# A recommendation tower on one core: scratch by quarters, stores in two parts, and another order of Gram steps, copies and turns

## The edit

The scratch tensor is laid out by quarter, so that the rows of a quarter's array lie one behind the other. A tile's stores are cut in two parts, the first 26 fields and the other 13, each issued when its own gathers have landed (twelve DMAs instead of eight), and the stores of tile t+1 are issued before the loads of the last quarter of tile t, where before they came after them. The semaphores of the gathers are split by part, those of the stores by tile parity. The first step loads its arrays in the order in which they are used. Context loads and result stores move from SyncE's queue to ScalarE's. Gram steps are issued after chunks 3 and 5 instead of 4 and 6, the second dense layer after chunk 4, and VectorE turns the hidden layer after chunk 3 instead of 2. ScalarE holds the next step's first array after the first Gram copy and its second after the second Gram copy, each one place later than before.

```diff
--- before.py
+++ after.py
@@ -46,17 +46,25 @@
 ROWS = [FIELDS * len(o) for o in OFFSETS]
 XROWS = FIELDS + max(max(o) for o in OFFSETS)
 
+PARTS = ((0, 26), (26, 13))
+
+STORES = (((0, 0, 26), (FIELDS, 0, XROWS - FIELDS)), ((26, 26, 13),))
+STORED = 16 * sum(len(s) for s in STORES)
+
 
 PRODUCTS = ((0, 3, 4), (0, None, 5), (0, 1, 1), (1, 3, 6), (1, 2, 2), (2, 0, 0), (2, 3, 3))
 CHUNKS = len(PRODUCTS)
 REST = 1
 BUFFERS = ARRAYS + 3
 CHUNK_INTO = {into: c for c, (_, _, into) in enumerate(PRODUCTS)}
+FIRST_ORDER = (0, 3, 1, 2)
 LOAD_ORDER = (1, 2, 0, 3)
+STORE_AHEAD = 3
 HELD = 3
 
-HIDDEN_TURN_AT = 2
-GRAM_AT = {4: (0, 1), 6: (2,)}
+HIDDEN_TURN_AT = 3
+GRAM_AT = {3: (0, 1), 5: (2,)}
+TOP2_AT = 4
 
 
 def product_rows(c):
@@ -85,7 +93,7 @@
                 tower(r, "top1")
             if n and c in GRAM_AT:
                 order.extend(("gram", n - 1, b) for b in GRAM_AT[c])
-            if r is not None and c == 5:
+            if r is not None and c == TOP2_AT:
                 tower(r, "top2")
             if r is not None and c == 6:
                 tower(r, "y")
@@ -125,7 +133,7 @@
         ids_sb = [sb(f"ids_sb{p}", [TILE, FIELDS], I32) for p in range(2)]
         x_rows = [sb(f"x_rows{p}", [TILE, FIELDS * DIM]) for p in range(2)]
 
-        x_fields = [nc.dram_tensor(f"x_fields{t}", (XROWS, TILE * DIM), F32, kind="Internal").ap()
+        x_fields = [nc.dram_tensor(f"x_fields{t}", (QUARTERS, XROWS, QCOLS), F32, kind="Internal").ap()
                     for t in range(TILES)]
 
         pairs = [[sb(f"{'array' if m < ARRAYS else 'pairs'}{m}_{s}", [ROWS[0], QCOLS]) for m in range(BUFFERS)]
@@ -150,8 +158,8 @@
 
         consts = sem("consts_loaded")
         ids_loaded = [sem(f"ids_loaded{p}") for p in range(2)]
-        gathered = [sem(f"gathered{p}") for p in range(2)]
-        stored = [sem(f"quarter{q}_stored") for q in range(QUARTERS)]
+        gathered = [[sem(f"gathered{p}_part{k}") for k in range(len(PARTS))] for p in range(2)]
+        stored = [[sem(f"x_stored{p}_{q}") for q in range(QUARTERS)] for p in range(2)]
         loaded = [[sem(f"array{m}_{s}_loaded") for m in range(ARRAYS)] for s in range(2)]
         ctx_loaded = sem("ctx_loaded")
         cleared = sem("buffers_cleared")
@@ -183,51 +191,40 @@
             def load_ids(t):
                 sp.dma_start(ids_sb[t % 2][:], ids[t * TILE:(t + 1) * TILE, :]).then_inc(ids_loaded[t % 2], 16)
 
-            def load_ctx(r):
-                sp.dma_start(z1_ctx[HID:, :], dense_t[:, r * PAIR:(r + 1) * PAIR]).then_inc(ctx_loaded, 16)
-
-            def store_x(t, q):
-
-                rows = x_rows[t % 2][q::QUARTERS, :].rearrange("b (f d) -> b f d", d=DIM)
-                cols = slice(q * QCOLS, (q + 1) * QCOLS)
-                to = x_fields[t][:, cols].rearrange("f (b d) -> b f d", d=DIM)
-                for f0, n in ((0, FIELDS), (FIELDS, XROWS - FIELDS)):
-                    sp.dma_start(to[:, f0:f0 + n, :], rows[:, 0:n, :]).then_inc(stored[q], 16)
+            def store_x(t):
+
+                for k, (_, fields) in enumerate(PARTS):
+                    sp.wait_ge(gathered[t % 2][k], 16 * fields * (t // 2 + 1))
+                    for q in range(QUARTERS):
+                        rows = x_rows[t % 2][q::QUARTERS, :].rearrange("b (f d) -> b f d", d=DIM)
+                        to = x_fields[t][q, :, :].rearrange("f (b d) -> b f d", d=DIM)
+                        for row, f, n in STORES[k]:
+                            sp.dma_start(to[:, row:row + n, :], rows[:, f:f + n, :]).then_inc(stored[t % 2][q], 16)
 
             def load_arrays(t, q):
                 n = t * QUARTERS + q
-                sp.wait_ge(stored[q], 32 * (t + 1))
-                for m in LOAD_ORDER:
+                sp.wait_ge(stored[t % 2][q], STORED * (t // 2 + 1))
+                for m in LOAD_ORDER if n else FIRST_ORDER:
                     if n >= 2:
                         sp.wait_ge(summed, CHUNKS * (n - 2) + CHUNK_INTO[m] + 1)
                     for s, offset in enumerate(OFFSETS[m]):
                         sp.dma_start(pairs[n % 2][m][s * FIELDS:(s + 1) * FIELDS, :],
-                                     x_fields[t][offset:offset + FIELDS, q * QCOLS:(q + 1) * QCOLS])\
+                                     x_fields[t][q, offset:offset + FIELDS, :])\
                           .then_inc(loaded[n % 2][m], 16)
-
-            def store_y(r):
-                sp.wait_ge(aux_copied, AUX["y", r])
-                sp.dma_start(y[:, r * PAIR:(r + 1) * PAIR], y_sb[:]).then_inc(y_stored, 16)
 
             for t in range(2):
                 load_ids(t)
             for dst, src in CONSTS:
                 sp.dma_start(dst, src).then_inc(consts, 16)
-            load_ctx(0)
+            store_x(0)
+            load_ids(2)
             for t in range(TILES):
-                sp.wait_ge(gathered[t % 2], 16 * FIELDS * (t // 2 + 1))
                 for q in range(QUARTERS):
-                    store_x(t, q)
-                if t + 2 < TILES:
-                    load_ids(t + 2)
-                for q in range(QUARTERS):
+                    if q == STORE_AHEAD and t + 1 < TILES:
+                        store_x(t + 1)
+                        if t + 3 < TILES:
+                            load_ids(t + 3)
                     load_arrays(t, q)
-                    r = ends_round(t * QUARTERS + q - 2)
-                    if r is not None:
-                        sp.wait_ge(aux_copied, AUX["top1", r, 1])
-                        load_ctx(r + 1)
-                        store_y(r)
-            store_y(ROUNDS - 1)
             sp.wait_ge(y_stored, 16 * ROUNDS)
 
         @block.gpsimd
@@ -237,20 +234,21 @@
                 if t >= 2:
                     pool.wait_ge(x_turned, t - 1)
                     for q in range(QUARTERS):
-                        pool.wait_ge(stored[q], 32 * (t - 1))
+                        pool.wait_ge(stored[p][q], STORED * (t // 2))
                 pool.wait_ge(ids_loaded[p], 16 * (t // 2 + 1))
                 for f in range(FIELDS):
                     pool.indirect_dma_start(
                         out=x_rows[p][:, f * DIM:(f + 1) * DIM], out_offset=None,
                         in_=tables[f], in_offset=bass.IndirectOffsetOnAxis(ap=ids_sb[p][:, f:f + 1], axis=0),
-                    ).then_inc(gathered[p], 16)
+                    ).then_inc(gathered[p][int(f >= PARTS[1][0])], 16)
 
         @block.vector
         def _(dve):
             def turn_x(t):
 
                 p = t % 2
-                dve.wait_ge(gathered[p], 16 * FIELDS * (t // 2 + 1))
+                for k, (_, fields) in enumerate(PARTS):
+                    dve.wait_ge(gathered[p][k], 16 * fields * (t // 2 + 1))
                 if t >= 2:
                     dve.wait_ge(aux_ready, AUX["gram", (t - 1) * QUARTERS - 1, LAST_GRAM])
                 nc.vector.transpose(
@@ -295,8 +293,7 @@
                 nc.vector.tensor_tensor(z1_ctx[0:HID, :], z1_ctx[0:HID, :], z1_odd[:], ALU.add)\
                   .then_inc(z1_summed, 1)
 
-            for p in range(2):
-                nc.vector.memset(hx[p][:, :, HID + FIELDS:2 * HID], 0.0).then_inc(cleared, 1)
+            nc.vector.memset(hx[0][:, :, HID + FIELDS:2 * HID], 0.0).then_inc(cleared, 1)
             nc.vector.memset(x_diag[:].rearrange("p l a g f -> p (l a g f)"), 0.0).then_inc(cleared, 1)
             for s in range(2):
                 nc.vector.memset(pairs[s][PRODUCTS[REST][2]][0:SHIFTED, :], 0.0).then_inc(cleared, 1)
@@ -320,6 +317,9 @@
             def copy(out, in_):
                 return nc.scalar.activation(out, in_, ACT.Copy)
 
+            def load_ctx(r):
+                act.dma_start(z1_ctx[HID:, :], dense_t[:, r * PAIR:(r + 1) * PAIR]).then_inc(ctx_loaded, 16)
+
             def hold(n, m):
 
                 act.wait_ge(loaded[n % 2][m], 16 * len(OFFSETS[m]) * (n // 2 + 1))
@@ -361,6 +361,8 @@
                 last.then_inc(aux_copied, 1)
 
             def take_z(r):
+                if r == 0:
+                    act.wait_ge(consts, 16 * len(CONSTS))
                 bank = aux_bank(("z1", r))
                 copy(z1_ctx[0:HID, :], bank[0:HID, 0:PAIR])
                 copy(z1_odd[:], bank[HID:2 * HID, 0:PAIR]).then_inc(aux_copied, 1)
@@ -376,6 +378,8 @@
             def take_top1(r):
                 for h in range(2):
                     relu(top1, aux_bank(("top1", r, h)), 2 * h, bias1)
+                if r + 1 < ROUNDS:
+                    load_ctx(r + 1)
 
             def take_top2(r):
                 relu(top2, aux_bank(("top2", r)), 0, bias2)
@@ -385,9 +389,13 @@
                     act.wait_ge(y_stored, 16 * r)
                 bank = aux_bank(("y", r))
                 copy(y_sb[:], bank[0:1, 0:PAIR]).then_inc(aux_copied, 1)
-
+                act.wait_ge(aux_copied, AUX["y", r])
+                act.dma_start(y[:, r * PAIR:(r + 1) * PAIR], y_sb[:]).then_inc(y_stored, 16)
+
+            load_ctx(0)
+            act.wait_ge(cleared, 1)
```

(8 more changed lines are left out.)

## The program it belongs to

```python
e = jnp.stack([tbl_0[ids[:, 0]], ..., tbl_38[ids[:, 38]]], axis=1)      # (2048, 39, 32)

def cin_layer(h0, h, W):                                                # W: (39 * Fi, 128)
    Wr = W.reshape(h0.shape[1], h.shape[1], W.shape[1])
    return jnp.einsum('bid,bjd,ijk->bkd', h0, h, Wr)

conv1 = cin_layer(e, e, W1)
hidden1, final1 = conv1[:, :64, :], conv1[:, 64:, :]
conv2 = cin_layer(e, hidden1, W2)
z = jnp.sum(jnp.concatenate([final1, conv2], axis=1), axis=2)           # (2048, 192)
h = jnp.concatenate([z, dense_ctx], axis=1)                             # (2048, 208)
h = jnp.maximum(h @ W_top1 + b_top1, 0.0)
h = jnp.maximum(h @ W_top2 + b_top2, 0.0)
y = h @ W_top3                                                          # (2048, 1)
```

## Where the time went without the edit

| | before |
|---|---|
| time, median of 3 runs | 1024.78 us (1023.43 to 1024.81) |
| the profiled execution's own time | 1020.29 us |
| its span in the trace | 1018.5 us |
| TensorE matmul busy (PE) | 807.1 us, 79% |
| VectorE busy (DVE) | 688.9 us, 68% |
| ScalarE busy (ACT) | 587.5 us, 58% |
| GpSimd busy, the gathers (POOL) | 589.7 us, 58% |
| granted TensorE clock, mean | 0.958 |
| DMA queue of SyncE | 142.00 MB, 56.6% of 16 engines' span |

### Profiler output for the unedited kernel

How to read it: one execution, slowest core, us unless ns; L and a number is a source line. 1 busy time by engine, 2 the same in 40 slices (tenths; PEclk the granted TensorE clock), 3 DMA queues, 4 the chain that set the end, 5 groups by cost and what they waited for, 6 DMA issues and landing times. The chain is left out here.

```text
span 1018.5 us, 22468 instructions
## 1 busy us (share of the span) xinstructions
PE 807.1 (79%) x9120; PEld 493.2 (48%) x9120; DVE 688.9 (68%) x606; ACT 587.5 (58%) x1169; POOL 589.7 (58%) x628
## 2 busy tenths in 40 slices
PE   0008687997879978897879978897869978798888
PEld 0004344563546545574546545474536644474446
DVE  3019697827984689828985688828967498838950
ACT  0015576546764666747764676746755677637761
POOL 6777777777777367762777367762777357100000
PEclk9999999898989989899999999898989999999999
DMA  4078778558883788648783778638884688617600
GB/s 144 13 161 197 158 194 182 141 110 188 186 205 83 155 203 183 172 95 200 183 208 79 165 197 179 171 93 185 185 178 105 135 213 186 185 58 190 172 1 1
DMA packets 187227, 153.70 MB, mean 151 GB/s; under 512 B 145842, under 2 KB 156708, under 8 KB 186996
## 3 DMA queue, kind: packets, MB, share of 16 engines
q1 hardware_dynamic: 167156, 142.00, 56.6%
q0 software_dynamic: 19968, 10.26, 7.6%
HBM read 136.70 MB, written 15.47 MB: 149 GB/s over the span
## 5 line engine op out<-in xcount | busy, mean ns | idle before, releaser
L243 POOL DMA_INDIRECT x_rows<-in_tbl,ids_sb x624 | 589.5, 945 | 281.9 <-issue 186.8
L282 DVE TENSOR_TENSOR array<-held_ps,array 117x1024 f32<-117x1024 f32 x256 | 301.2, 1217 | 158.6 <-ACT held_ps L321 151.9
L442 PE MATMUL hidden_ps<-pairs,w_pair 117*32 117x256 f32 (+1 forms) x3072 | 223.3, 414 | 117.1 <-DVE pairs L282 101.8
L442 PE MATMUL hidden_ps<-array,w_pair 117*32 117x256 f32 x4096 | 275.1, 393 | 40.4 <-DVE array L282 39.2
L321 ACT ACTIVATE held_ps<-array 117x1024 f32<-117x1024 f32 x192 | 195.9, 1021 | 157.1 <-DMA array<-x_fields 101.3
L457 PE MATMUL aux_ps<-x_diag,hx 128*128 128x160 f32 x1024 | 179.7, 320 | 41.4 <-ACT gram_x L321 41.2
L282 DVE TENSOR_TENSOR pairs<-held_ps,array 117x1024 f32<-117x1024 f32 x128 | 153.7, 1201 | 68.4 <-DMA array<-x_fields 68.4
L442 PEld LDWEIGHTS hidden_ps<-pairs,w_pair 117*32 117x32 f32 (+1 forms) x3072 | 93.0, 116 | 219.5 <-issue 101.8
L442 PEld LDWEIGHTS hidden_ps<-array,w_pair 117*32 117x32 f32 x4096 | 122.0, 112 | 154.6 <-DVE array L282 72.0
L457 PEld LDWEIGHTS aux_ps<-x_diag,hx 128*128 128x128 f32 x1024 | 147.7, 195 | 96.2 <-ACT gram_x L321 49.0
L321 ACT ACTIVATE gram_h<-aux_ps 64x240 f32<-64x240 f32 (+1 forms) x384 | 131.0, 341 | 76.6 <-PE aux_ps L457 69.8
(11 more groups left out here) (22 smaller groups left out, 173.3 us busy)
## 6 DMA issues: line engine op xcount, KB each, us to landing
array<-x_fields SPq DMA_DIRECT2D x768, 156.0 KB
x_rows<-in_tbl,ids_sb POOLq DMA_INDIRECT x624
x_fields<-x_rows SPq DMA_DIRECT2D x64, 156.0 KB
x_fields<-x_rows SPq DMA_DIRECT2D x64, 80.0 KB
w_second<-in_w_pairs SPq DMA_DIRECT2D x1, 1280.0 KB
w_final<-in_w_final SPq DMA_DIRECT2D x1, 640.0 KB
wt<-in_w_top SPq DMA_DIRECT2D x1, 512.0 KB
ids_sb<-in_ids SPq DMA_DIRECT2D x16, 19.5 KB
```

Of the source, the lines that this page charges most:

```text
L243: pool.indirect_dma_start(out=x_rows[p][:, f * DIM:(f + 1) * DIM], out_offset=None, in_=tables[f], in_offset=bass.IndirectOffsetOnAxis(ap= ...
L282: nc.vector.tensor_tensor(bufs[into][0:rows, :], factor[0:rows, :], bufs[sbuf_m][0:rows, :], ALU.mult).then_inc(products, 1)
L442: last = nc.tensor.matmul(hidden_ps[n % 2][KTILE * g:KTILE * (g + 1), h * half:(h + 1) * half], w_pair[0:rows, c, h * KTILE:(h + 1) * KTIL ...
```

## Timing with the edit

Slower: a run takes 1.1% more time than it did.

| | before | after |
|---|---|---|
| time, median | 1022.73 us (1020.03 to 1024.81) | 1033.55 us (1030.55 to 1036.60) |
| ratio, 95% interval | | 1.0107 (1.0079 to 1.0135) |
| span in the trace | 1018.5 us | 1034.8 us |
| TensorE busy | 807.1 us | 816.9 us |
| VectorE busy | 688.9 us | 687.2 us |

A forecast was written before the change was run, and what follows sets the result against it. Apart from the start, TensorE and VectorE were taken as nearly balanced, with waits at long steps and tile starts. 1025 us - 35 (stores) + 10 (order) = 1000 us; predicted 998 us, range 955 to 1035, faster 0.72.

The forecast's parts named there:

- 35 us from the stores ahead of the last quarter's loads: Even tiles: the long step between stores and use hides the stores, about 5 us per round, seven rounds, 35 us less.
- the odd tiles at no cost: Odd tiles: the same stall one step earlier, if anything larger with twelve stores for eight; nothing in the sum.
- The order's 10 us: ScalarE's hold of the next first factor behind the first Gram copy: 0.5 us for some 20 unhidden steps, 10 us.
- The start: First tiles: split first store and new load order bring about 9 us, early tiles wait for gathers; nothing counted together.
- The rival that came nearest: Gram wait stretches 48 short steps by 1.2 us, odd tiles' stall grows 2 us: 70 against 35, 1055 us; slower 0.22.

## Afterwards

### Why the prediction was wrong

The forecast was 998 us, 955 to 1035, and most likely faster: 1025 us, less 35 us from the moved stores, plus 10 us for the new order, which makes 1000. The time of 1033.55 us lies just inside the range and on the other side of the time before: 1.0107 times (1.0079 to 1.0135).

**The main cause of the loss is the new place of ScalarE's two holds.** Each stands behind a Gram copy, and the first of these copies waits for TensorE. With those two holds alone put back and everything else of the change kept, the kernel took 1016.39 us, 0.9948 (0.9917 to 0.9980) of the time before; with them moved, 1.0107. The move costs about 1.6%, some 16 us, more than the whole loss of 1.1%. The new order alone, on the kernel before, made it 1045.18 us, 1.0223 times (1.0159 to 1.0288). ScalarE runs its program in order, as the trace shows: at 374.05 us it starts a Gram copy after 1.52 us of waiting, at 375.57 the hold, and VectorE, idle for 1.72 us, its next product at 376.63. The Trainium skill, Perfetto Trace Analysis, in its section on per-engine timelines, calls the execution of ScalarE and VectorE strictly first in, first out; the trace agrees with it in these rows.

**The main cause of the missing gain is that the moved stores won nothing on balance.** With the old order of Gram steps, turns, second dense layer and holds, and the stores, the layout and the queues as changed, the kernel took 1022.18 us, 1.0022 (0.9995 to 1.0050) of the time before, where the prediction had 35 us less.

Point by point:

- *Step that failed: 35 us from the stores ahead of the last quarter's loads.* The prediction gave the even tiles 5 us per round, times seven, without a working. The boundary that it read closes an odd tile, and even there the step of 16.2 us holds only 3.7 us besides the 10.1 us of a step and the 2.4 us of the turn; the even tiles' last step, 15.60 us, holds 3.1. The mechanism came as foretold: the wait at their end is gone, and that step fell to 12.32 us, 3.3 us per round (2.0 us with the old order). The odd tiles took it back.

- *Step that failed: the odd tiles at no cost.* The prediction called their wait the same, if anything larger, since twelve stores are issued for eight, and put nothing into the sum. The step at the tile's end lost 5.0 us (17.43 to 12.44), but that of the third quarter, behind which the loads of the last one are awaited, gained 8.6 (10.39 to 18.95). The difference, 3.6 us per round (2.2 with the old order), eats the gain of the even tiles. In the traces most of it goes with the number of stores: with eight stores in one part, still ahead, the third quarter's step took 15.78 us, which leaves 0.4 us of the 3.6. SyncE issued the eight in 9.7 us instead of 12.0 in the same stretch. The kernel took 1027.17 us, 1.0064 (1.0033 to 1.0094) of the time before.

- *The order's 10 us came near by compensation, which is luck.* The prediction named the mechanism, a hold behind a Gram copy behind TensorE, and priced it at 0.5 us for some 20 steps. The order as a whole cost 8.7 us in the changed kernel (1.0107 less 1.0022). But the moved holds by themselves cost 16 us, and the later turn and the earlier Gram steps, which had no term in the sum, gave some 7.5 us back (1.0022 less 0.9948). In the changed kernel a wait for the hold, of 0.6 to 3.1 us, stands between most steps that don't wait for loads or for the turn of a tile: the first step of the even tile went from 10.27 to 11.44 us and that of the odd tile from 10.10 to 11.76 us, while the odd tile's second step got shorter, 11.62 to 10.76 us. On the kernel before, the same order cost 2.2%; why it costs less with the moved stores stays open.

- *A part of the price that the prediction didn't see: TensorE's clock.* With a hold behind a Gram step, VectorE's pace hangs on TensorE's. In the changed kernel the wait of VectorE at the end of a tile's first step was, from the ninth step on, 0.76 us in the seven where the granted clock stayed at 1.00 and 1.7 to 3.1 us in the seven where it fell; in the kernel before such a step took 10.07 us at a mean clock of 0.66 and 10.06 us at 1.00. The rows stand in the last section.

- *The start.* About 9 us of gain, lost again to the gathers, was the expectation, and nothing was counted. The first product came 10.6 us earlier (64.29 against 74.86 us), yet the ninth step began 5.3 us later (182.03 against 176.76). SyncE takes the stores of tile 1 before the loads of tile 0's last quarter, and so stands waiting 16.4 us for the gathers of tile 1; VectorE then waits 15.53 us. The first row is of SyncE's waits between 79 and 107 us (total, times, longest), the second its queue, the third VectorE, all of the changed kernel:

```profile
SPq L202 <- DMA x_rows<-in_tbl,ids_sb: 16.4, 2, 10.7
```

```profile
90.23 14.78 SPq L202 DMA_DIRECT2D x_fields<-x_rows  x12
```

```profile
117.62 1.23 DVE L280 TENSOR_TENSOR pairs<-held_ps,array 117x1024 f32<-117x1024 f32 x1 [15.53 <-DMA array<-x_fields]
```

- *The rival that came nearest.* The strongest way to the other side was the Gram wait in all 48 short steps together with a larger wait in the odd tiles, 70 us against the 35. Both happened, at far less than 70 us. (70 less 35 on 1025 us makes 1060, not the 1055 given.)

The two traces account for the 16.3 us between their spans: 5.3 us up to the ninth step, 15.4 us over the six rounds from there (710.91 against 695.56 us), 1.3 us and 3.0 us less in the last steps and after the last first product. The medians lie 10.8 us apart; the profiled execution before was 2.4 us below its median and the one after 3.1 us above. Nor does a trace show the whole 16 us of the holds: VectorE waits 24.1 us per round for holds with them moved and 16.8 us with them put back, but 6.4 us of the difference come back as waits for loads and for the sums ahead of the turn.

Moving the stores behind the last quarter's loads again, with all else changed, made the kernel slower, 1053.91 us or 1.0335 times (1.0272 to 1.0399). So with twelve stores and the new order the place ahead is the better one, though it brings nothing against the old kernel.

Left open: what the scratch by quarters is worth. With the old layout in the changed kernel the time was 1039.27 us, 1.0206 (1.0143 to 1.0268), but its rounds are as long in the trace. Context loads and result stores on ScalarE's queue were not tried alone.

### What to carry to other kernels

When an engine works in order and feeds the busiest one, an instruction of its that waits for a third engine must not stand ahead of the copy the busiest one needs next; here two such places cost 1.6%. Test the parts of a change apart: here the new chunks of the Gram steps and the turn, a gain of some 0.7% with the holds at their old places, were hidden by the holds. A wait for transfers that is moved to another step is not removed: look for the step where its deadline now falls, and whether anything long lies between. Splitting a transfer into more issues had a price here that every tile paid, twelve stores taking some 2 us more of the issuing queue than eight, while the earlier first part brought a gain only at the start.

### What the runs showed of the hardware

The issue of a tile's stores, the same bytes in the same runs of 128 bytes, took 12.04 us in twelve parts and 9.72 us in eight at the same place in the program; from the third tile on the means are 11.2 and 9.0 us.

After the pause of TensorE in the odd tile's last quarter (9.09 us before its first matmul at 409.20 us), its granted clock stood at 0.50, the 1.2 GHz level, and a chunk of matmuls took 1.93 us instead of 1.07 us. Windows of the changed kernel, with busy time and count of each engine, then the granted clock, the DMA share and GB/s:

```profile
409.00:411.00 2.00, 1.80 (x16) 0.60 (x16) 1.96 (x3) 1.94 (x5) 1.70 (x2) 0.50 0.89 202
...
413.00:415.00 2.00, 2.00 (x24) 0.95 (x20) 2.00 (x3) 1.03 (x1) 0.56 (x1) 0.50 0.61 139
...
417.00:419.00 2.00, 2.00 (x20) 1.74 (x23) 2.00 (x2) 1.05 (x3) 0.00 (x0) 1.00 0.68 178
```

VectorE hardly felt it: that step took 12.45 us, the even tiles' last 12.32 us.

It was felt where VectorE waits for a hold behind a Gram step. In the changed kernel, from the ninth step on, seven first steps of a tile had a clock of 1.00 throughout and took 10.88 to 10.90 us; in the other seven it fell, and they took 11.85 to 13.26 us. Two such steps of odd tiles follow, as windows, by a chunk of TensorE, and by VectorE's first product after each; TensorE's third chunk, the last but one ahead of the Gram step, took 1.95 us in the first and 1.07 us in the second:

```profile
364.78:376.63 11.85, 9.57 (x117) 5.07 (x109) 9.99 (x10) 7.15 (x14) 8.69 (x10) 0.86 0.67 159
841.66:852.56 10.90, 8.30 (x117) 4.27 (x109) 10.01 (x10) 7.19 (x14) 8.02 (x9) 1.00 0.61 162
```

```profile
369.98 1.95 PE L450 MATMUL hidden_ps<-array,w_pair 117*32 117x256 f32 x16
...
846.73 1.07 PE L450 MATMUL hidden_ps<-array,w_pair 117*32 117x256 f32 x16 [0.24 <-DVE array L280]
```

```profile
376.63 1.23 DVE L280 TENSOR_TENSOR pairs<-held_ps,array 117x1024 f32<-117x1024 f32 x1 [1.72 <-ACT held_ps L318]
...
852.56 1.23 DVE L280 TENSOR_TENSOR pairs<-held_ps,array 117x1024 f32<-117x1024 f32 x1 [0.76 <-ACT held_ps L318]
```

TensorE had stood idle for 0.9 and 1.4 us in both steps before this chunk, so what made the clock fall in one and not in the other isn't shown. In the kernel before, where the first hold stood ahead of the Gram copies, such a fall left VectorE's step as it was:

```profile
293.94:304.01 10.07, 9.21 (x90) 4.45 (x91) 9.94 (x10) 7.49 (x14) 7.55 (x8) 0.66 0.76 210
...
823.76:833.82 10.06, 7.22 (x92) 3.79 (x93) 9.93 (x9) 7.43 (x15) 7.62 (x9) 1.00 0.81 220
```

A lower mean clock doesn't by itself make the kernel slower: with the holds put back it was 0.937, with TensorE busy for 807.4 us, and the median 1016.39 us. That the falls lengthen the waits is read from these rows; no run changed the clock alone.
